# Middle attention: score products as pairs of 64 partitions over 8 widened key variants

## The diff under test

The 16 heads are split into two halves of 64 partitions. The columns of the weights for queries, keys and values, the rows of the output weight and the null vectors are reordered accordingly while they are loaded. There are 8 widened copies of the keys instead of 16, and each serves one head in the upper and one in the lower half. The scores of a unit are two products of 64 rows, one in each half, into two banks, where there were two products of 128 rows; for `lt` even, whose four heads lay in one bank, they now lie in two. The mask is added by two products, ahead of them for `lt` even and behind them for `lt` odd. The spreading of the keys takes two GpSimd operations for each sequence instead of four. The core of the diff:

```diff
-    head = (np.arange(P)[:, None] % (P // 2) // HD == np.arange(H)[None, :]).astype(f32)
+    joint = np.arange(P).reshape(2, 2, P // 4).transpose(1, 0, 2).reshape(P)
+    mid = [rows[joint] for rows in mid]
+    at = np.arange(P)[:, None]
+    variant = (at % (P // 4) // HD == np.arange(VARIANTS)[None, :]).astype(f32)
+    unit, place = np.arange(H)[None, :] // 4, np.arange(H)[None, :] % 4
+    own = (at % (P // 4) // HD + VARIANTS * (at // (P // 2)) == VARIANTS * (place // 2) + 2 * unit + place % 2).astype(f32)
...
-    q_ready=(4, 1), kT_ready=(0, 1), k_ready=(1, 4),
+    q_ready=(4, 1), kT_ready=(0, 1), k_ready=(1, 2),
...
-        kz = shared[:, 0:2 * H * T].rearrange("p (s h t) -> p s h t", s=2, h=H)
+        kz = shared[:, 0:2 * VARIANTS * T].rearrange("p (s h t) -> p s h t", s=2, h=VARIANTS)
...
-        LOADS = 10, 11, 5
+        LOADS = 10, 11, 10
+        PREPARED = 15
...
-            if lt % 2 == 0 and not L.ffn:
-                return ps[:, 2 * (n % 2), :].rearrange("p (h k) -> p h k", h=4)
...
-                             mid_w[:, M_O:M_END].rearrange("(g h d) n -> h g d n", g=G, h=4)[h]).then_inc(permuted, 16)
+                             mid_w[:, M_O:M_END].rearrange("(s g m d) n -> s m g d n", s=2, g=G, m=2)[h // 2, h % 2]).then_inc(permuted, 16)
                 sp.dma_start(null_by_half.rearrange("(h g d) n -> h g d n", h=4, g=G)[h],
-                             rows[0, R_VN:R_VN + P].rearrange("(g h d n) -> h g d n", g=G, h=4, n=1)[h]).then_inc(permuted, 16)
+                             rows[0, R_VN:R_VN + P].rearrange("(s g m d n) -> s m g d n", s=2, g=G, m=2, n=1)[h // 2, h % 2]).then_inc(permuted, 16)
...
-            load(wm[:, 0:M_O], mid_w[:, 0:M_O], loaded_third)
+            for half in range(2):
+                for kind in range(2):
+                    load(wm[:, 0:M_V].rearrange("p (m b c) -> p b m c", m=4, b=4)[:, 2 * half + kind, :, :],
+                         mid_w[:, 0:M_V].rearrange("p (m b c) -> p b m c", m=4, b=4)[:, 2 * kind + half, :, :], loaded_third)
+            for side in range(2):
+                load(wm[:, M_V:M_O].rearrange("p (g s c) -> p s g c", g=G, s=2)[:, side, :, :],
+                     mid_w[:, M_V:M_O].rearrange("p (s g c) -> p s g c", s=2, g=G)[:, side, :, :], loaded_third)
...
+                    bank = 2 * (s % 2)
+                    q0 = (lt % 2) * P
+                    behind = lt % 2
                     if half == 0:
                         if later(k) or s > 1:
                             pe.wait_ge(*S.at("exp_done", UNITS * k + s - 1))
+                    if half != behind:
                         pe.wait_ge(*S.at("q_ready", b + 1))
-                        pe.wait_ge(*S.at("k_ready", G * b + g + 1))
-                    bank = 2 * (s % 2)
-                    q0 = (lt % 2) * P
-                    n = half
-                    q = mid_q[:, j, q0:q0 + P]
-                    heads = kz[:, j, 4 * g + 2 * n:4 * g + 2 * n + 2, 0:keys(lt)]
-                    behind = lt % 2 == 1
-                    if behind:
-                        to = ps[:, bank + n, :]
-                    else:
-                        if n == 0:
-                            pe.matmul(ps[:, bank, :], mk[:, B_ID:B_ID + P], mk[:, B_M0:B_M0 + 512],
-                                      start=True, stop=False)
-                        to = ps[:, bank, 256 * n:256 * n + 256]
-                    to = to.rearrange("p (h k) -> p h k", h=2)
-                    last = pe.matmul(to, q, heads, start=behind, stop=not behind and n == 1)
-                    if behind:
-                        last = pe.matmul(to[:, :, P:T], mk[:, B_ID:B_ID + P],
-                                         mk[:, B_M0:B_M0 + 2 * P].rearrange("p (h k) -> p h k", h=2),
-                                         start=False, stop=True)
+                        pe.wait_ge(*S.at("k_ready", 2 * b + g // 2 + 1))
+                    for side in range(2):
+                        to = ps[:, bank + side, :].rearrange("p (h k) -> p h k", h=2)
+                        if half == behind:
+                            last = pe.matmul(to[:, :, keys(lt) - P:keys(lt)], mk[:, B_ID:B_ID + P],
+                                             mk[:, B_M0:B_M0 + 2 * P].rearrange("p (h k) -> p h k", h=2),
+                                             start=not behind, stop=bool(behind))
+                        else:
+                            rows = slice(DH * side, DH * side + DH)
+                            last = pe.matmul(to[:, :, 0:keys(lt)], mid_q[rows, j, q0:q0 + P],
+                                             kz[rows, j, 2 * g:2 * g + 2, 0:keys(lt)],
+                                             start=bool(behind), stop=not behind)
...
-            dve.tensor_scalar(null_q[:, :], head_mask, col[:, C_NULL:C_NULL + 1], None, ALU.mult).then_inc(prep, 1)
+            for half in range(2):
+                for kind in range(2):
+                    to, at = (P // 4) * (2 * half + kind), (P // 4) * (2 * kind + half)
+                    dve.tensor_copy(null_joint[to:to + P // 4, :], col[at:at + P // 4, C_NULL:C_NULL + 1]).then_inc(prep, 1)
+            dve.wait_ge(prep, 12)
+            dve.tensor_scalar(null_q[:, :], own_mask, null_joint[:, 0:1], None, ALU.mult).then_inc(prep, 1)
             dve.memset(eps[:, :], EPS).then_inc(prep, 1)
             dve.memset(minus_one[:, :], -1.0)
             dve.memset(minus_half[:, :], -0.5).then_inc(prep, 1)
-            dve.wait_ge(prep, 11)
+            dve.wait_ge(prep, PREPARED)
...
-                        head_mask[:, 4 * g:4 * g + 4].unsqueeze(2).broadcast_to(shape), ALU.mult)\
+                        variant_mask[:, 4 * g:4 * g + 4].unsqueeze(2).broadcast_to(shape), ALU.mult)\
...
-                        for g in range(G):
+                        for g in range(2):
...
-                        for g in range(G):
+                        for g in range(2):
```

More of the change, by code:

```diff
@@ L35 @@
 VD = 8
+VARIANTS = H // 2
 E, TOPK, DFF = 32, 4, 128
@@ L80 @@
 T_HEAD = T_ID + P
-T_IOTA = T_HEAD + H
+T_OWN = T_HEAD + VARIANTS
+T_IOTA = T_OWN + H
 T_CID = T_IOTA + E
@@ L127, in shape_constants @@
     sixteen = np.tile(np.arange(TILES, dtype=f32) * P, (P, 1))
-    table = np.concatenate(ffn + mid + [np.eye(P, dtype=f32), head, iota, blocks, first_row, answer,
+    table = np.concatenate(ffn + mid + [np.eye(P, dtype=f32), variant, own, iota, blocks, first_row, answer,
                                         ANSWERS + part, sixteen,
@@ L389, in build @@
         ident = tb[:, T_ID:T_ID + P]
-        head_mask = tb[:, T_HEAD:T_HEAD + H]
+        variant_mask = tb[:, T_HEAD:T_HEAD + VARIANTS]
+        own_mask = tb[:, T_OWN:T_OWN + H]
         iota = tb[:, T_IOTA:T_IOTA + E]
@@ L393, in build @@
         bias_col = sb("bias_col", [P, QB + KB])
+        null_joint = sb("null_joint", [P, 1])
         null_q = sb("null_q", [P, H])
@@ L730, in _ @@
             pe.wait_ge(loaded_first, 16 * LOADS[0])
-            pe.wait_ge(prep, 11)
+            pe.wait_ge(prep, PREPARED)
             def attention(L):
@@ L1396, in _ @@
             act.wait_ge(loaded_first, 16 * LOADS[0])
-            act.wait_ge(prep, 11)
+            act.wait_ge(prep, PREPARED)
             act.wait_ge(cleared, 1)
@@ L1541, in _ @@
             pool.wait_ge(loaded_first, 16 * LOADS[0])
-            pool.wait_ge(prep, 11)
+            pool.wait_ge(prep, PREPARED)
             def attention(L):
```

## What the kernel has to compute

```python
def middle_attention(x):                 # x: (8, 256, 128), layer-normalised
    qs, ks = heads(x @ wq_sem), heads(x @ wk_sem)               # 16 heads of 4
    qg, kg = rope(heads(x @ wq_geo)), rope(heads(x @ wk_geo))   # 16 heads of 4
    v = heads(x @ wv)                                           # 16 heads of 8
    # a null key and a null value stand ahead of each head's keys and values
    scores = (qs @ ks_full.T) / sqrt(4) + (qg @ kg_full.T) / sqrt(4)
    probs = softmax(where(causal, scores, -1e9))
    return (probs @ v_full) @ wo

x = x + 0.5 * ffn(layernorm(x))
x = x + middle_attention(layernorm(x))
x = x + 0.5 * ffn(layernorm(x))
```

## Baseline

| | value |
|---|---|
| time, median of 3 runs | 1281.7 us |
| the profiled execution's own time | 1278.44 us |
| its span in the profile | 1276.3 us |
| busy over the span | TensorE 80%, VectorE 65%, GpSimd 47%, ScalarE 44% |
| chain of waits over the span | TensorE 58%; line 855, the score products of the middle attention, 6% |
| line 855, first and last start | 532.9 and 766.5 us |
| stretch from 652 to 692 us, busy | TensorE 35.49, VectorE 30.35, ScalarE 22.81, GpSimd 10.28 us; granted clock 1.00 |
| stretch from 732 to 772 us, busy | TensorE 35.39, VectorE 32.74, ScalarE 22.01, GpSimd 14.93 us; granted clock 1.00 |

### One profiled run, no edit

How to read it: one execution, slowest core, us unless ns; L and a number is a source line. 1 busy time by engine, 2 the same in 40 slices (tenths; PEclk the granted TensorE clock), 3 DMA queues, 4 the chain that set the end, 5 groups by cost and what they waited for, 6 DMA issues and landing times.

```text
span 1276.3 us, 25295 instructions
## 1 busy us (share of the span) xinstructions
PE 1016.5 (80%) x7773; PEld 730.2 (57%) x7834; DVE 824.4 (65%) x2020; ACT 560.2 (44%) x2140; POOL 602.8 (47%) x762
## 2 busy tenths in 40 slices
PE   2799999998738884399999988999999988288760
PEld 1576666676526663255555555776676665166550
DVE  4788888986414333377777778888898865234334
ACT  0456655556412220155555554565555565032210
POOL 1424555654335777422233332245565544537772
PEclk9899999999959998699999999999999999699985
DMA  8122222110013331100000001122231100133324
GB/s 258 50 90 73 86 85 91 58 56 20 18 49 91 99 100 30 59 26 17 17 17 2 2 34 51 59 89 76 91 107 55 49 25 19 42 86 94 95 58 165
DMA packets 86239, 82.53 MB, mean 65 GB/s; under 512 B 15951, under 2 KB 66792, under 8 KB 86112
## 3 DMA queue, kind: packets, MB, share of 16 engines
q1 hardware_dynamic: 69376, 60.61, 15.8%
q0 software_dynamic: 10240, 17.35, 4.1%
q10 hardware_dynamic: 6496, 2.95, 0.9%
HBM read 39.22 MB, written 24.91 MB: 50 GB/s over the span
## 4 chain that ended last, share of the span: by engine, by line
PE 58%; DVE 12%; issue 10%; POOL 8%; SPq 4%; DMA 4%; ACT 4%; POOLq 0%; DVEq 0%
PE ps L873 10%; PE ps L828 7%; PE ps L890 7%; PE ps L758 6%; PE ps L855 6%; POOL answers L1698 5%; PE ps L792 4%; PE ps L780 3%; PE ps L820 3%; ACT prob L1428 2%; SPq L711 2%; PE ps L968 2%; DVE shift L1146 2%; SPq L705 2%; PE ps L901 2%
## 5 line engine op out<-in xcount | busy, mean ns | idle before, releaser
L1428 ACT ACTIVATE prob<-ps,shift 128x128 f32<-128x128 f32 (+1 forms) x768 | 312.4, 421 | 123.4 <-DVE shift L1146 122.6
L1698 POOL DMA_INDIRECT answers<-yraw,qT x192 | 187.9, 978 | 111.3 <-DVE yraw L1364 58.8
L1146 DVE TENSOR_REDUCE shift<-ps 128x4 f32<-128x512 f32 (+1 forms) x192 | 182.6, 951 | 51.2 <-PE ps L828 24.3
L873 PE MATMUL ps<-tb,prob 128*128 128x128 f32 x1152 | 171.0, 284 | 0.1
L1151 DVE COPY pT<-ps 128x512 f32<-128x512 f32 x192 | 131.7, 686 | 44.4 <-PE ps L873 44.2
L873 PEld LDWEIGHTS ps<-tb,prob 128*128 128x128 f32 x1152 | 123.2, 142 | 63.9 <-issue 60.6
L1428 ACT ACTIVATION_READ_ACCUMULATOR prob<-ps,shift 128x1 f32 x768 | 158.5, 206 | 0.0
L1645 POOL DMA_INDIRECT routed<-row_out,row_at x128 | 129.2, 1009 | 25.8 <-issue 22.8
L890 PE MATMUL ps<-pT,v 128*64 128x256 f32 x768 | 111.6, 396 | 11.6 <-issue 8.9
L828 PE MATMUL ps<-keyT,qT 64*128 64x256 f32 (+1 forms) x1024 | 119.4, 352 | 0.0
L1457 ACT ACTIVATE yraw<-ps 128x256 f32<-128x256 f32 x128 | 49.2, 384 | 154.7 <-PE ps L890 154.7
(11 more groups left out here) (155 smaller groups left out, 1758.5 us busy)
## 6 DMA issues: line engine op xcount, KB each, us to landing
swapped<-rot_b SPq DMA_DIRECT2D x160, 128.0 KB, 2.1
qT<-routed SPq DMA_DIRECT2D x192, 68.0 KB, 1.9
shared<-in_w_up SPq DMA_DIRECT2D x32, 256.0 KB, 3.2
shared<-in_w_down SPq DMA_DIRECT2D x32, 128.0 KB, 2.8
swapped<-answers SPq DMA_DIRECT2D x8, 512.0 KB, 3.7
shared<-answers SPq DMA_DIRECT2D x8, 512.0 KB, 6.8
answers<-yraw,qT POOLq DMA_INDIRECT x192
routed<-nothing ACTq DMA_DIRECT2D x1, 2244.0 KB, 10.4
```

The lines of the kernel that those rows point to most:

```text
L873: last = pe.transpose(ps[:, BANK_SIDE + bank, h * P:(h + 1) * P], prob[:, s % 4, h, c * P:(c + 1) * P], ident)
L1146: dve.tensor_reduce(shift[:, lt % 2, 4 * g:4 * g + 4], score_view(L, s, lt), AX.X, ALU.max, negate=True)\
L1428: last = act.activation(prob[:, s % 4, h, 0:keys(lt)], score_view(L, s, lt)[:, h, :], ACT.Exp, bias=shift[:, lt % 2, one:one + 1], accum_o ...
L1698: pool.indirect_dma_start(answers, bass.IndirectOffsetOnAxis(rows_in[:, g % XSLOTS, b, R_ID:R_ID + 1].bitcast(U32), 0), ey[:, g % YSLOTS, ...
```

## Forecast, written ahead of the run

The prediction took TensorE to bound the middle attention: 38 us from halved score products, less 3 for masks, left 35, of which 26 came through. Less about 5 lost at the start, 21 us gained gave 1261 us, range 1246 to 1274.

## Measured

Run time went down by 1.1%.

The changed kernel takes 1267.3 us in the median of 4 runs (1263.62 to 1271.31), beside 1282.24 us for the kernel before (4 runs, 1280.55 to 1283.63). The ratio is 0.9885 with a 95% interval of 0.9851 to 0.9918, so 15 us are gained, with 10.5 to 19 us inside the interval. The execution that was profiled took 1266.13 us and its span is 1264.3 us; the one of before had 1276.3 us, so the two traces that are compared here stand 12.0 us apart. That is less than 15 us because the profiled execution of the kernel before (1278.44 us) was faster than any of its four runs.

A forecast was written before the change was run, and what follows sets the result against it.

The forecast's parts named there:

- The bound: Middle attention, about 533 to 768 us: TensorE sets the pace, busy 36 of 40 us; line 855's score products are dearest.
- GpSimd's halved spreading: Spreading of the keys in the middle attention, 32 operations of 1.89 us: claimed to lie off the path.
- The price of a pair: Middle attention's score products: a pair of 64-row products costs one full-height product, 0.57 us, so 107.4 us busy halves.
- the products' 77 us on the chain of waits: Line 855's 6% of 1276 us in the middle attention; half of it, 38 us, is what the path can give.
- The part that comes through: Middle attention: about three quarters of the 35 us was let through, 26 us, as VectorE then ends more waits.
- Three quarters of 35 us: Middle attention: 35 us is left of 38 after 3 us for masks; about three quarters, 26 us, is gained.
- VectorE ending more of the waits: Middle attention: VectorE, three quarters busy with a 1.22 us row maximum per odd unit, holds back part of the gain.
- The masks: Even units of the middle attention issue two mask products instead of one, some 0.1 us each, 3 us in all.
- The loss at the start: Start of the kernel: six loads at 4.5 us and four small copies at 0.7 lose about 5 us on the path.
- the six loads: Sync queue at the start, ahead of the first row exchange: one 0.74 us load becomes six at 0.88 us, 4.5 us.
- The four small copies: Copies in the preparation, claimed to add 0.7 us to the loss on the path.
- The sum: Whole kernel: 26 us gained in the middle attention less about 5 lost at the start, 21 us gained, 1261 us.

## Review

### Why the prediction was right, and which terms were off

**The bound was named rightly.** TensorE was said to set the pace of the middle attention and its score products to be the dearest group. After the change the stage from the first to the last score product is 19.2 us shorter (214.6 us beside 233.8) and TensorE has 19.3 us less to do in it. When the two products of a pair were put on one half of the array, so that they had to follow each other, a pair of 512 columns took 1.91 us instead of 1.06 and the kernel 1320.0 us instead of 1267.3: the two halves working at once are the main cause of the gain. Part of that loss, though, goes with a lower granted clock (0.85 in the stage instead of 0.95). GpSimd's halved spreading was said to lie off the path; putting the full spreading back cost 2.3 us of the stage, so it lies nearly off the path.

**The price of a pair was too low.** The forecast was that a pair costs what one full-height product did, so that the products' 77 us on the chain of waits would halve and give 38. In the chain over the stage, before and after (855 and 867 are the score products, 857 and 862 the masks, 873 and 883 the turning of the probabilities, 901 and 911 the products with the values):

```profile
by line: PE ps L855 31.9%; PE ps L873 18.4%; PE ps L901 9.9%; PE ps L758 6.4%; DVE pT L1151 4.8%; issue 4.7%; DVE xr L1245 4.2%; DVE shift L1146 3.2%; PE ps L857 3.0%; PE ps L766 1.6%; PE ps L763 1.3%; PE ps L792 1.3%; ACT prob L1428 1.3%; 
```

```profile
by line: PE ps L867 20.8%; PE ps L883 20.6%; PE ps L911 11.0%; PE ps L772 7.6%; issue 5.3%; DVE pT L1166 5.1%; PE ps L862 5.0%; DVE xr L1260 4.6%; DVE shift L1161 3.8%; PE ps L780 2.4%; PE ps L806 2.2%; PE ps L777 2.1%; ACT prob L1443 1.4%;
```

The products went from 31.9% of 233.8 us, 75 us, to 20.8% of 214.6, 45 us: 30 us and not 38. In order of time the chain of the kernel before has these, one product of 512 columns and then two of 256, each in two records:

```profile
642.13 0.86 PE ps L855 x2
...
653.96 0.86 PE ps L855 x4
```

A full-height product of 512 columns took 0.86 us of the chain, and a pair takes 1.06; one of 256 took 0.43, and a pair takes 0.63. Each pair carries 0.2 us on top, 13 us for 64 pairs; the chain goes through some 46 of them, so about 9 us lie on it, which is roughly what the 30 us lack. The FFN attention, from which the forecast took its price of 0.57 us busy a pair, hides this: two pairs of 256 columns come there in one burst, and the chain of the kernel before has 1.06 us for the burst,

```profile
60.24 1.06 PE ps L828 x8
```

which is 2 x 0.43 + 0.2. Shared by two pairs, the 0.2 us looked like the ragged end that every product shows in busy time. Alone in its burst, a pair of 256 columns is busy 0.78 us (25.0 us for 32 pairs). In the kernel with both products on one half a burst of 512 columns cost 1.91 us, 2 x 0.86 + 0.2, so the 0.2 us belongs to the burst of 64-row products, whether they run together or not.

**The part that comes through.** Three quarters of 35 us, 26, were let through; 19.2 came, about two thirds of the 30. The forecast put the rest down to VectorE ending more of the waits. The two chain rows say otherwise: VectorE's lines nearly hold their us (transposed copy 11.2 and 10.9, residual 9.8 and 9.9, row maximum 7.5 and 8.2), while the other products of TensorE take about 7 us more, among them those with the null key, for the values and for the output (lines 766, 763 and 792 before, 780, 777 and 806 after) by 1 to 2 us each, with a granted clock of 0.95 instead of 0.96 in the stage. The masks, forecast at 3 us more, grew by little over 1 us: 10.7 us after, beside 7.0 us of line 857 and 2.4 us of line 851, too small for the row, before. So most of what came back lay on TensorE, not on VectorE; why its other products take more of the chain was not tested.

**The loss at the start was forecast at 5 us and measured at 5.1 us at the stage's first product.** The place was right: with nothing but the six loads put into the kernel before, it lost 4.7 us (2.3 to 7), and with the loads moved out of the start the stage began 4.4 us earlier. The sizes were partly off. The loads hold the queue 6.1 us longer, not 4.5 (1.15 us each on average instead of 0.88). Only 3.5 us of that reach the first FFN product, because before the change the queue was not on the chain there: the exchange of rows waited for VectorE's rotation, and afterwards it waits for the loads (chain of waits, two lines before and two after):

```profile
24.26 0.79 DVE rot_b L1093 x2
25.38 0.62 SPq L661
```

```profile
26.00 1.81 SPq L622
30.09 0.60 SPq L675
```

The four small copies take 0.67 us of VectorE, as priced (0.7 us), but they cost the path next to nothing: with the copies left in and the loads moved away, the first FFN product started at 41.6 us beside 41.5 before. How 3.5 us at that product became 5.1 us at the stage was not traced. That the sum came out at 5 us is in part luck.

**The sum.** 26 gained and 5 lost made 21 us and 1261; the traces give 19.2 - 5.1 - 2.1 = 12.0 us, and the medians 15. The 2.1 us right behind the stage, where the clock was lower in the changed kernel (0.76 instead of 0.86), were not foreseen. The range of 1246 to 1274 us held the time.

### What to carry to other kernels

Products that use half the array's partitions pay when they are paired, but read the price of the pair from where it stands in the chain of waits, burst by burst: a fixed cost that two pairs share in one place is paid in full where a pair stands alone. A group's busy time divided by its count can hide such a cost, as the FFN attention's 0.57 us a pair did here. And a reordering that is done by the loads is not free just because its data are needed late: look at what is issued behind these loads on the same queue.

### What the runs showed of the hardware

- A burst of 64-row fp32 products between other work of TensorE cost 0.2 us more than full-height products of the same columns (0.86 us for 512, 0.43 for 256): 1.06 us for a pair of 512 columns, 0.63 for one of 256, 1.06 for two pairs of 256, 1.91 for two products of 512 on one half. The Trainium skill's page "TensorEngine Tiling (Array Packing)" says under "Key Properties" that changing the tiling mode drains TensorE; these numbers agree with a fixed cost at the change, but no run here shows the drain itself.
- Two 64-row products in different halves ran together, 1.06 us instead of 1.91 for 512 columns, 1.8 times as fast. The same page of the Trainium skill gives up to 2 times for a dimension of at most 64 under "Theoretical Speedup".
- With the products on one half only, TensorE's granted clock over the stage was 0.85, beside 0.95 in the changed kernel, though TensorE was busy 262.26 of 278 us. That kernel was forecast at about 1286 us and took 1320.0; the clock is one part of the 34 us, and doubled pairs that cost twice what was allowed for them are the other.
- Six strided loads of one weight occupied the sync queue for 6.87 us at the start, where one load of the same bytes took 0.74 us. Issued from 244 us on, the same six held it for 3.7 us, 0.51 to 0.80 us each, so their price depended on where they stood and not on their pieces alone.
